# A graph transformer layer on one core: the rows of foreign edges left out of the gathers by an index over the table's end

## The chip, the cores and the metric

One core of one Trainium2 chip. The metric is the time of one execution on the device in microseconds (us), the median over several runs. The core has five engines that run side by side, each through its own list of instructions, and that wait for one another through semaphores: TensorE (PE; PEld are its weight loads), VectorE (DVE), ScalarE (ACT), GpSimd (POOL) and SyncE (SP), which only issues DMAs. 16 DMA engines move data between HBM and the on-chip memories.

## The reference

One layer of a graph transformer over 6250 nodes with 128 features and 100,000 edges, 8 heads of 16 features, 8 node types and 8 edge types. The edges are sorted by their target `dst`. Cut to what matters:

```python
k, q, v = (_decomp(x, node_type, comp, basis) for each of the three)      # a matrix for each node type
kt = einsum('nhi,thij->tnhj', k, relation_att)[edge_type, src]            # one row for each (type, source)
e = (q[dst] * kt).sum(-1) * relation_pri[edge_type] * scale
m = segment_max(e, dst);  ex = exp(e - m[dst]);  a = ex / segment_sum(ex, dst)[dst]
vt = einsum('nhi,thij->tnhj', v, relation_msg)[edge_type, src]
agg = segment_sum(a[..., None] * vt, dst)
out = relu(_decomp(agg, node_type, comp_a, basis_a) + x @ loop_weight + bias)
return layernorm(x + out)
```

## The kernel before

All nodes are padded to 49 blocks of 128. The kernel has three stages.

**Stage 1, the table.** For each block of nodes TensorE projects x (L1812), VectorE combines the bases by node type (L511, L514), TensorE turns the result (L1821) and multiplies it with the relations of all 8 edge types (`table_rows`, L1833), ScalarE copies the products into one of four staging slots (L1505), and SP stores the slot to `table` in HBM (L1138), 1 MB for a block. `table` has 6272 x 8 = 50,176 rows of 1 KB, one for each node and edge type; a row holds k and v as an edge of that type sees them. A slot can be filled again when its store has landed. Beside this, POOL prepares the edges: they are cut into 784 tiles of 128, and each tile into one item for every block of targets that it touches, 832 items in all, 26 groups of 32. An edge of a tile that belongs to another block than the item's gets no lane in the item's one-hot matrix, so it adds nothing, but its row is fetched. POOL loads the items' edges by seven indirect DMAs (L1331), works out `lanes` (block start minus target, L1352) and the row number `srcf` = src x 8 + edge type (L1354 to L1357), and signals `s_lanes_rows`; TensorE turns both (`turn_items`, L1795) through bank 0 of PSUM, in the blocks listed in `ITEMS_AT`, and VectorE copies them out (L584). Bank 0 also serves for turning x (L1770) and for the node-type products (L1782); each user waits until the one before has been copied out. Then POOL loads the items' keys (L1359), works out the carries (L1364 to L1378) and clears small tiles and at last `agg` (L1386); that clearing is the fifth count of `s_stage0`. After it POOL waits for the table's last store.

SP's list is written by hand. In the middle of the table's stores, ahead of that of block 41 (`QUERIES_AT`), `queries_in` (L1116 to L1126) waits for `s_stage0`, loads the query bases (L1119) and two chunks of x, and copies the first two groups' indices (L1087).

**Stage 2, the edges.** For each group POOL issues 32 gathers (L1402), each of 128 rows of `table` into `kv`, by the indices of one column of `idx_now`. `kv` holds two groups; a batch of four gathers waits until VectorE has weighed the batch two groups back (L764). The other engines follow batch by batch: ScalarE makes the one-hot matrices (L1576, L1583), TensorE turns them and fetches each edge's query (L1915, L1931), VectorE multiplies and reduces to scores (L656, L666), the maxima of each target run through scans (L700 to L754), VectorE weighs the values (L764), TensorE sums them by target (L1987), VectorE adds the sums to `agg` (L813). Before the first group, TensorE and VectorE also make the queries of all nodes (L1883, L639).

**Stage 3, the output.** For seven chunks of nodes: division by the sums, a last projection, ReLU, residual and layer norm, some 100 us.

Of the kernel before, what the change touches and what calls it, by code (L numbers as in the profile page):

```python
# [5 lines left out]
def graph_transformer_layer(  # L6
# [38 lines left out]
    ALU, ACT, AX = mybir.AluOpType, mybir.ActivationFunctionType, mybir.AxisListType  # L45

    P = 128
    N, D = x.shape
    E = src.shape[0]
    T, H, DK, _ = rel_att.shape  # L50
# [6 lines left out]
    NP = BLOCKS * P  # L57
# [18 lines left out]
    IPR = 7  # L76
# [4 lines left out]
    RW = 32  # L81
    RG = D // RW
    SLOTS = 4

    WR = 4
    WORK = 4 * P + 2 * 4 * P + 2 * 4 * D + WR * 4 * W + 2 * IH * P + 3 * IH * P
# [11 lines left out]
    with ctx:  # L98
        def sb(name, shape, dt=f32):
            return ctx.enter_context(nc.sbuf_tensor(name, shape, dt))  # L100
# [4 lines left out]
        def sem(name):  # L105
            return ctx.enter_context(nc.semaphore(name))
# [23 lines left out]
        kv = sb("kv", [P, 2 * G * 2 * D])  # L130
# [10 lines left out]
        idx_now = [sb(f"idx_now{r}", [P, G], i32) for r in range(2)]  # L141
# [22 lines left out]
        s1 = Space(kv, 2 * G * 2 * D)  # L164
# [3 lines left out]
        kvT = s1.take(2 * 2 * P).rearrange("p (r k n) -> p r k n", r=2, k=2)  # L168
        stage = s1.take(SLOTS * T * 2 * D).rearrange("p (s t f) -> p s t f", s=SLOTS, t=T)
        w1 = Space(work, WORK)  # L170
# [28 lines left out]
        rows3 = a0.take(TPR * 3 * P)  # L199
# [3 lines left out]
        irows = s0i.rearrange("p (c k e) -> p c k e", c=IPR, k=3)  # L203
        irow = s0i.rearrange("p (c f) -> p c f", c=IPR)
        lanes = a0.take(IPR * P).rearrange("p (c e) -> p c e", c=IPR)
        krow = a0.take(3 * ITEMS, 1).rearrange("p (k i) -> p k i", k=3)
        etf = tfl[:, 0:IPR * P].rearrange("p (c e) -> p c e", c=IPR)
        srcf = pairs[0][:, 0:IPR * P].rearrange("p (c e) -> p c e", c=IPR)
# [59 lines left out]
        s_lanes_rows = sem("s_lanes_rows")  # L268
# [18 lines left out]
        s_table_split = sem("s_table_split")  # L287
        s_table_stored = [sem(f"s_table_stored{r}") for r in range(SLOTS)]

# [10 lines left out]
        s_gathered = [[sem(f"s_gathered{r}_{b}") for b in range(NBATCH)] for r in range(2)]  # L300
# [55 lines left out]
        def slot_uses(slot):  # L356
            return len(range(slot, BLOCKS, SLOTS))

# [3 lines left out]
        def stage_of(n, g):  # L362
            return stage[:, n % SLOTS, :, :].rearrange("p t (k q c) -> p k t q c", k=2, q=RG)[:, :, :, g, :]

        def bank_of(g):
            return PB[4 + g][:, :].rearrange("p (k t c) -> p k t c", k=2, t=T)

        TILES_AT, STARTS_AT, BIAS_AT, QUERIES_AT = 4, 9, 24, BLOCKS - 8
        COLUMNS_AT = [13, 14, 16, 17, 19, 20, 21]
        ITEMS_AT = [34, 35, 37, 38]  # L370
        ITEM_TURNS = [(0, 0, 4), (0, 4, IPR), (1, 0, 4), (1, 4, IPR)]

        MX_SCAN, MX_CARRY, MX_TOP, MX_DIFF, MX = 2, 12, 17, 18, 20
# [44 lines left out]
        def query_terms(blocks):  # L418


            ch, c = (blocks - 1) // CB, (blocks - 1) % CB
            done = min(c1 for _, c1 in QGROUPS if c1 > c)
            return (ch * CB + done) * (NB - 1)
# [16 lines left out]
        def after(engine, s, base, per, k):  # L440


            if known(base) and base * per + k <= 0:
                return
            engine.wait_ge(s, base * per + k)
# [6 lines left out]
        def hold_apart(engine):  # L452


            engine.sem_inc(s_hold, 1)
# [3 lines left out]
        def _(dve):  # L459
# [104 lines left out]
            def bias_terms():  # L564

                dve.wait_ge(s_last_weights_loaded, 16 * 5)
                did(v.memset(ones3, 1.0))
                did(v.tensor_copy(bias_p[:, 0, :], bias_in))
                did(v.tensor_tensor(bias_in, bias_in, bias_p[:, 0, :], ALU.subtract))
                did(v.tensor_copy(bias_p[:, 1, :], bias_in))  # L570
                did(v.tensor_tensor(bias_in, bias_in, bias_p[:, 1, :], ALU.subtract))
                did(v.tensor_copy(bias_p[:, 2, :], bias_in))
                for k in range(3):
                    did(v.tensor_copy(bias3[32 * k:32 * k + 32, :], bias_p[32 * k:32 * k + 32, k, :]), "bias")

            def copy_items(i):

                a, k0, k1 = ITEM_TURNS[i]
                if i == 0:
                    dve.wait_ge(s_item_starts, 16)  # L580
                dve.wait_ge(s_items_turned, a * IPR + k1)
                turned = (neg_lane, rows_idx)[a][:, :].rearrange("e (p c) -> e c p", c=IPR)
                for k in range(k0, k1):
                    v.tensor_copy(turned[:, k, :], PB[0][:, (k - k0) * P:(k - k0 + 1) * P])\  # L584
                        .then_inc(s_items_copied, 1)
# [15 lines left out]
            for n_ in range(BLOCKS):  # L601
# [13 lines left out]
                if n_ == BIAS_AT:  # L615
                    bias_terms()
                if n_ in ITEMS_AT:
                    copy_items(ITEMS_AT.index(n_))

            last = BLOCKS - 1  # L620
            for g in range(2, RG):

                dve.wait_ge(s_table_product, last * RG + g + 1)
                after(dve, s_table_stored[last % SLOTS], last // SLOTS, 16, 0)
                v.tensor_copy(stage_of(last, g), bank_of(g)).then_inc(s_table_split, 1)
# [411 lines left out]
        def _(sp):  # L1037
# [90 lines left out]
            for n in range(BLOCKS):  # L1128
# [6 lines left out]
                if n == BLOCKS - 1:  # L1135
                    sp.wait_ge(s_table_split, 2)
                sp.wait_ge(s_table_copied, copied(n))
                sp.dma_start(table[n * P * T:(n + 1) * P * T, :].rearrange("(p t) f -> p t f", t=T),  # L1138
                             stage[:, n % SLOTS, :, :]).then_inc(s_table_stored[n % SLOTS], 16)

# [106 lines left out]
        def _(pool):  # L1247
            g_ = nc.gpsimd
# [39 lines left out]
            def did(ins):  # L1288

                n[0] += 1  # L1290
                ins.then_inc(s_chain, 1)
                pool.wait_ge(s_chain, n[0])
# [10 lines left out]
            for k in range(3):  # L1303
                pool.dma_start(bias_in[32 * k:32 * k + 1, :], bias.rearrange("(a d) -> a d", a=1))\
                    .then_inc(s_last_weights_loaded, 16)
            pool.wait_ge(s_setup, mark["tiles"])
            pool.dma_start(tile_blocks.rearrange("k (p c) -> p k c", c=TPR), fc[0:TROWS, 0:2, :])\
                .then_inc(s_tile_blocks_out, 16)
# [21 lines left out]
            for k in range(IPR):  # L1330
                pool.indirect_dma_start(  # L1331
                    out=irow[:, k, :], out_offset=None, in_=tile_rows,
                    in_offset=bass.IndirectOffsetOnAxis(ap=ic[:, 0, k:k + 1], axis=0)).then_inc(s_item_rows, 16)
# [20 lines left out]
            did(g_.tensor_copy(srcf, irows[:, :, 1, :]))  # L1354
            did(g_.tensor_copy(etf, irows[:, :, 2, :]))
            did(g_.tensor_scalar(srcf, srcf, float(T), None, ALU.mult))
            g_.tensor_tensor(srcf, srcf, etf, ALU.add).then_inc(s_lanes_rows, 1)  # L1357
            pool.wait_ge(s_item_keys, 32)
            pool.dma_start(krow, item_keys.rearrange("(a k) i -> a k i", a=1)).then_inc(s_item_keys, 16)  # L1359

# [32 lines left out]
            def gather(g, par, use):  # L1393
                after(pool, s_indices[par], use, 16, 16)
                for b in range(NBATCH):

                    after(pool, s_weighted, g - 2, NBATCH, b + 1)
                    hold_apart(pool)
                    for u in range(4):
                        i = b * 4 + u  # L1400
                        o = (par * G + i) * 2 * D
                        pool.indirect_dma_start(  # L1402
                            out=kv[:, o:o + 2 * D], out_offset=None, in_=table,
                            in_offset=bass.IndirectOffsetOnAxis(ap=idx_now[par][:, i:i + 1], axis=0))\
                            .then_inc(s_gathered[par][b], 16)

            gather(0, 0, 0)
            gather(1, 1, 0)
            with pool.Fori(1, GROUPS // 2) as it:
                gather(it * 2, 0, it)  # L1410
                gather(it * 2 + 1, 1, it)
# [349 lines left out]
        def _(pe):  # L1761
            t_ = nc.tensor

            def turn_x(ch, u):
                if u == 0:
                    pe.wait_ge(s_x_loaded[ch % 2], ch // 2 * 32 + 32)
                bank_free()
                c0, c1 = XU[u]
                for c in range(c0, c1):
                    mm = t_.transpose(PB[0][:, (c - c0) * P:(c - c0 + 1) * P], x_in[ch % 2][:, c * D:(c + 1) * D],  # L1770
                                      ident[:, :])
                mm.then_inc(s_x_turned, 1)
                bank0.append((s_xT_copied, ch * 2 + u + 1))
# [14 lines left out]
            def turn_items(i):  # L1788

                a, k0, k1 = ITEM_TURNS[i]  # L1790
                if i == 0:
                    pe.wait_ge(s_lanes_rows, 1)
                bank_free()
                for k in range(k0, k1):
                    t_.transpose(PB[0][:, (k - k0) * P:(k - k0 + 1) * P], (lanes, srcf)[a][:, k, :],  # L1795
                                 ident[:, :]).then_inc(s_items_turned, 1)
                bank0.append((s_items_copied, a * IPR + k1))
# [45 lines left out]
            for n in range(BLOCKS + 2):  # L1843
# [9 lines left out]
                if ch + 1 < CHUNKS:  # L1853
                    if at == 4:
                        coefficients(ch + 1)
                    if at == 5:
                        turn_x(ch + 1, 0)
                if n in ITEMS_AT:
                    turn_items(ITEMS_AT.index(n))
                if n == 2:  # L1860
# [310 lines left out]
```

## Time and profile before

| what | us |
|---|---|
| median of 3 runs (1347.71 to 1348.10) | 1347.79 |
| the profiled execution's own time | 1347.53 |
| its span, first to last instruction | 1344.9 |
| TensorE busy | 1048.6 |
| VectorE busy | 978.5 |
| POOL busy | 927.1 |
| ScalarE busy | 780.3 |
| POOL's 832 gathers, busy | 792.4 |

The profile shows one execution. An engine's busy time is the sum of its instructions' times without its waits; a share says nothing of which engine the others wait for. That is read from the chain of work that ended last, from the waits in front of a line's instructions, and from the times at which a stage's first and last instruction began. "issue" is time in which an engine waited for nothing that the profile shows. In a row of the timeline the first two numbers are start and duration in us, and the bracket gives the idle time ahead of it and what ended it.

### The profile page before, as it was taken

Reading aid. Unit: us, or ns where it says so; the run is one execution under the profiler, and the core shown is the slowest. Engines: PE = TensorE matmul, PEld = TensorE weight load, DVE = VectorE, ACT = ScalarE, POOL = GpSimd, SP = SyncE. Lnnn points to the kernel's source line nnn. Section 1 sums busy time; section 2 is a strip of 40 time slices with the busy share of each in tenths; the row PEclk is TensorE's granted clock in tenths of the full one; section 3 lists DMA queues with packets and bytes.
Section 4 is the critical chain, followed back from the end, with each engine's and each line's share of the span. In section 5 each row is a group of like instructions: output and inputs, shape, how many; then the busy total and the mean of one; then the engine's idle time right before and its main releaser. Section 6 shows DMA issues by size and latency. Waiting matters only on the chain.

```text
span 1344.9 us, 29677 instructions
## 1 busy us (share of the span) xinstructions
PE 1048.6 (78%) x6702; PEld 858.0 (64%) x6703; DVE 978.5 (73%) x2826; ACT 780.3 (58%) x2221; POOL 927.1 (69%) x962
## 2 busy tenths in 40 slices
PE   6999999778767777786767787777777767776797
PEld 3545554577667666676756676676666656765796
DVE  6797748777777677767767677676767767666876
ACT  3767757766656565655546565455665546664144
POOL 3575817777777777777777777777777777777341
PEclk9999989988888688878778888677988878888899
DMA  6989785444434444443444444444443344346475
GB/s 186 364 324 367 311 326 159 113 118 117 119 110 118 118 116 116 118 118 108 117 119 116 115 117 114 115 115 116 117 117 112 113 119 116 112 116 186 165 252 172
DMA packets 111867, 207.43 MB, mean 154 GB/s; under 512 B 23598, under 2 KB 75853, under 8 KB 104533
## 3 DMA queue, kind: packets, MB, share of 16 engines
q0 software_dynamic: 41680, 113.71, 29.9%
q1 hardware_dynamic: 68100, 91.79, 19.2%
q14 instruction: 142, 1.16, 0.3%
q10 hardware_dynamic: 1920, 0.36, 0.2%
q8 instruction: 25, 0.41, 0.1%
HBM read 146.99 MB, written 59.58 MB: 154 GB/s over the span
## 4 chain that ended last, share of the span: by engine, by line
POOL 34%; PE 24%; issue 20%; DVE 12%; DVEq 4%; DMA 3%; ACT 3%; POOLq 0%; SPq 0%; ACTq 0%
POOL kv L1402 34%; PE pb L1812 6%; PE pb L1833 3%; PE pb L1883 3%; DVE agg L813 3%; PE pb L1987 3%; DVEq L784 3%; PE pb L1931 2%; PE pb L2093 2%; DMA kv<-table,idx_now 2%; DVE work L764 1%; PE pb L1915 1%; ACT work L1576 1%; DVE kv L514 1%; DMA kv<-base_rows 1%
## 5 line engine op out<-in xcount | busy, mean ns | idle before, releaser
L1402 POOL DMA_INDIRECT kv<-table,idx_now x832 | 792.4, 952 | 285.3 <-issue 248.1
L813 DVE TENSOR_TENSOR agg<-agg,pb 128x136 f32 x832 | 240.6, 289 | 204.2 <-issue 74.7
L1987 PE MATMUL pb<-work,onehot 128*128 128x136 f32 x1664 | 321.6, 324 | 77.2 <-DVE agg L813 47.2
L1987 PEld LDWEIGHTS pb<-work,onehot 128*128 128x128 f32 x1664 | 267.7, 225 | 97.3 <-issue 76.5
L1931 PE MATMUL pb<-q_all,work 128*128 x1664 | 266.8, 312 | 1.2 <-ACT work L1589 0.4
L1589 ACT ACTIVATE work<-pb 128x512 f32<-128x512 f32 x208 | 123.5, 594 | 232.3 <-PE pb L1915 231.5
L1576 ACT ACTIVATE work<-lane,neg_lane 128x128 f32<-128x128 f32 x800 | 252.9, 389 | 0.0
L1931 PEld LDWEIGHTS pb<-q_all,work 128*128 128x128 f32 x1664 | 242.9, 223 | 8.5 <-issue 7.4
L1915 PE MATMUL pb<-ident,onehot 128*128 128x128 f32 x832 | 152.9, 313 | 55.1 <-ACT onehot L1583 52.1
L656 DVE TENSOR_TENSOR work<-kv,pb 128x512 f32<-128x512 f32 x208 | 142.1, 683 | 69.9 <-DMA kv<-table,idx_now 49.9
L1915 PEld LDWEIGHTS pb<-ident,onehot 128*128 128x128 f32 x832 | 106.7, 158 | 78.8 <-ACT onehot L1583 73.3
L666 DVE TENSOR_REDUCE work<-work 128x32 f32<-128x512 f32 x208 | 141.2, 679 | 0.3
L764 DVE TENSOR_TENSOR work<-kv,pb 128x512 f32<-128x512 f32 x200 | 135.9, 680 | 0.9
L1583 ACT ACTIVATE onehot<-work 128x512 f32<-128x512 f32 x200 | 125.9, 630 | 14.7
L1505 ACT ACTIVATE kv<-pb 128x512 f32<-128x512 f32 x194 | 100.2, 602 | 40.5 <-PE pb L1833 40.5
L1612 ACT ACTIVATE pb<-work 128x32 f32<-128x32 f32 x200 | 42.9, 215 | 133.4 <-DVE run_top L751 77.5
L1812 PE MATMUL pb<-work,kv 128*128 128x512 f32 x196 | 107.3, 632 | 3.3 <-DVE kv L514 3.2
L514 DVE SCALAR_TENSOR_TENSOR kv<-pb,onehot,kv 128x128 f32<-128x128 f32 x294 | 80.3, 341 | 0.5 <-PE pb L1812 0.5
L1951 PE MATMUL pb<-ident,work 128*1 128x128 f32 x104 | 20.9, 338 | 70.8 <-DVE work L701 70.7
L1960 PE MATMUL pb<-ones,end_out 1*128 1x1 f32 x208 | 39.3, 306 | 35.7 <-DVE end_out L728 35.7
L1960 PEld LDWEIGHTS pb<-ones,end_out 1*128 1x128 f32 x208 | 37.1, 264 | 44.5 <-DVE end_out L728 44.5
L1833 PE MATMUL pb<-onehot,kv 32*128 32x256 f32 x784 | 60.4, 406 | 0.5 <-ACT kv L1505 0.5
(230 smaller groups left out, 1204.0 us busy)
## 6 DMA issues: line engine op xcount, KB each, us to landing
table<-kv SPq DMA_DIRECT2D x49, 1024.0 KB, 5.6
kv<-table,idx_now POOLq DMA_INDIRECT x832, 2.9
onehot<-coef_rows SPq DMA_DIRECT2D x4, 1024.0 KB, 5.4
seg<-item_bias SPq DMA_DIRECT2D x52, 64.0 KB
kv<-base_rows SPq DMA_DIRECT2D x7, 448.0 KB, 5.4
kv<-in_x_dram SPq DMA_DIRECT2D x8, 384.0 KB, 5.6
pair<-in_x_dram SPq DMA_DIRECT2D x24, 128.0 KB
base_rows<-pair SPq DMA_DIRECT2D x24, 128.0 KB
```

Source lines behind the costliest of these rows:

```text
L656: v.tensor_tensor(prod[:, b % 2, :, :], rows_of(par, b)[:, :, 0:D], PB[2 + b % 2][:, :].rearrange("p (u d) -> p u d", u=4), ALU.mult)\
L666: v.tensor_reduce(sc[:, :, l0:l0 + 4].rearrange("p h l -> p l h"), prod[:, b % 2, :, :].rearrange("p u (h k) -> p u h k", h=H), AX.X, ALU. ...
L764: v.tensor_tensor(w[:, :, 0:D].rearrange("p u (h k) -> p u h k", h=H), rows.rearrange("p u (h k) -> p u h k", h=H), weights_of(b).unsqueez ...
L813: v.tensor_tensor(a, a, PB[banks[i // 2 % len(banks)]][:, (i % 2) * 256:(i % 2) * 256 + W], ALU.add).then_inc(s_added, 1)
L1402: pool.indirect_dma_start(out=kv[:, o:o + 2 * D], out_offset=None, in_=table, in_offset=bass.IndirectOffsetOnAxis(ap=idx_now[par][:, i:i + ...
L1576: square = a_.activation(sq[:, u, :], lane[:, :], ACT.Square, bias=neg_lane[:, bass.ds(g * G + b * 4 + u, 1)])
L1583: a_.activation(onehot[:, o:o + 4 * P], sq[:, :, :].rearrange("p u e -> p (u e)"), ACT.Relu, bias=1.0, scale=-1.0).then_inc(s_one_hot, 1)
L1589: a_.activation(spread[:, b % 2, :, :].rearrange("p u e -> p (u e)"), PB[0][:, :], ACT.Copy)\
L1812: t_.matmul(PB[2 + half][:, :], xT[:, c * P:(c + 1) * P], Bkv[:, 2 * half:2 * half + 2, :, :].rearrange("p b k d -> p (b k d)"), start=Tru ...
L1915: mm = t_.transpose(PB[0][:, u * P:(u + 1) * P], onehot[:, o:o + P], ident[:, :])
L1931: mm = t_.matmul(PB[2 + b % 2][:, u * D:(u + 1) * D], spread[:, b % 2, u, :], q_all[:, bass.ds(blks[u] * D, D)], start=True, stop=True)
L1987: mm = t_.matmul(PB[banks[k % len(banks)]][:, u * 256:u * 256 + W], onehot[:, o:o + P], wv[:, b % WR, h * 2 + u, :], start=True, stop=True)
```

## The change

Edges of an item's tile that belong to another block than the item's get a row number that is raised by `SKIP` = 50,176, the number of rows of the table, so that it lies over the table's end. The gathers are given the last valid row number as a limit, and rows over it are left out; their places in `kv` keep what was there. So that this is always a number, the part of `kv` that stage 1 doesn't use is cleared once. An edge is foreign when its lane value is over 0 or under -127; the first edge of each tile is not looked at and always fetched. The turns of lanes and row numbers move from blocks 34, 35, 37 and 38 to blocks 36, 37, 39 and 40.

```diff
+    SKIP = NP * T
...
+        skipped = rows3[:, 0:IPR * (P - 1)].rearrange("p (c e) -> p c e", c=IPR)
...
-        ITEMS_AT = [34, 35, 37, 38]
+        ITEMS_AT = [36, 37, 39, 40]
...
+            did(g_.memset(kv[:, s1.at:], 0.0))
             pool.wait_ge(s_setup, mark["tiles"])
...
-            g_.tensor_tensor(srcf, srcf, etf, ALU.add).then_inc(s_lanes_rows, 1)
+            did(g_.tensor_tensor(srcf, srcf, etf, ALU.add))
+
+            for foreign, limit in ((ALU.is_gt, 0.0), (ALU.is_lt, float(1 - P))):
+                did(g_.tensor_scalar(skipped, lanes[:, :, 1:P], limit, float(SKIP), foreign, ALU.mult))
+                ins = g_.tensor_tensor(srcf[:, :, 1:P], srcf[:, :, 1:P], skipped, ALU.add)
+                if foreign == ALU.is_gt:
+                    did(ins)
+            ins.then_inc(s_lanes_rows, 1)
...
-                            in_offset=bass.IndirectOffsetOnAxis(ap=idx_now[par][:, i:i + 1], axis=0))\
-                            .then_inc(s_gathered[par][b], 16)
+                            in_offset=bass.IndirectOffsetOnAxis(ap=idx_now[par][:, i:i + 1], axis=0),
+                            bounds_check=NP * T - 1, oob_is_err=False).then_inc(s_gathered[par][b], 16)
```

POOL's list between the row numbers and the load of the items' keys, before (`onehot` holds `srcf`, `agg` holds `lanes` and `skipped`):

```order
L1354 CAST onehot<-agg 128x896 [waits s_chain]
L1355 CAST onehot<-agg 128x896 [waits s_chain]
L1356 TENSOR_SCALAR onehot<-onehot 128x896 [waits s_chain]
L1357 TENSOR_TENSOR onehot<-onehot 128x896 [waits s_chain]
L1359 DMA agg<-item_keys 1x16x168 [waits s_item_keys]
L1364 MEMSET carries 1x1 [waits s_item_keys]
```

The same place in POOL's list now:

```order
L1358 CAST onehot<-agg 128x896 [waits s_chain]
L1359 CAST onehot<-agg 128x896 [waits s_chain]
L1360 TENSOR_SCALAR onehot<-onehot 128x896 [waits s_chain]
L1361 TENSOR_TENSOR onehot<-onehot 128x896 [waits s_chain]
L1364 TENSOR_SCALAR agg<-agg 128x889 [waits s_chain]
L1365 TENSOR_TENSOR onehot<-onehot,agg 128x7x127 [waits s_chain]
L1364 TENSOR_SCALAR agg<-agg 128x889 [waits s_chain]
L1365 TENSOR_TENSOR onehot<-onehot,agg 128x7x127 [waits s_chain]
L1370 DMA agg<-item_keys 1x16x168 [waits s_item_keys]
L1375 MEMSET carries 1x1 [waits s_item_keys]
```

Four steps have come in, and the signal that the rows are ready, the load of the keys and all that POOL does behind it stand after them.

TensorE's list around the first turn of the lanes before, in block 34 (`pb<-ident,agg` is the turn):

```order
L1821 MATMUL pb<-ident,kv 128x128
L1812 MATMUL pb<-work,kv 128x512 [waits s_terms]
L1795 MATMUL pb<-ident,agg 128x128 [waits s_xT_copied,s_lanes_rows]
L1795 MATMUL pb<-ident,agg 128x128 x3
L1833 MATMUL pb<-onehot,kv 128x256 [waits s_table_copied,s_kvT_copied]
```

And now, in block 36, where L1781 is the turn of x:

```order
L1832 MATMUL pb<-ident,kv 128x128
L1823 MATMUL pb<-work,kv 128x512 [waits s_terms]
L1781 MATMUL pb<-ident,kv 128x128 [waits s_xT_copied]
L1781 MATMUL pb<-ident,kv 128x128 x2
L1806 MATMUL pb<-ident,agg 128x128 [waits s_xT_copied,s_lanes_rows]
L1806 MATMUL pb<-ident,agg 128x128 x3
L1844 MATMUL pb<-onehot,kv 128x256 [waits s_table_copied,s_kvT_copied]
```

The turn now stands right behind another use of bank 0 and waits for that one's copy.

## Rows read from the trace of the kernel before

**Rows 1.** Page, parts 1 and 4: busy engines, and the chain by engine

```profile
PE 1048.6 (78%) x6702; PEld 858.0 (64%) x6703; DVE 978.5 (73%) x2826; ACT 780.3 (58%) x2221; POOL 927.1 (69%) x962
...
POOL 34%; PE 24%; issue 20%; DVE 12%; DVEq 4%; DMA 3%; ACT 3%; POOLq 0%; SPq 0%; ACTq 0%
```

**Rows 2.** Line L1402: ns min/median/max, then idle before it (us, times)

```profile
L1402 POOL DMA_INDIRECT kv<-table,idx_now x832: 946/949/1233, 195.8 to 1240.5; - x167
...
  issue: 248.1, 814
  DMA table<-kv: 32.0, 1
  DVE work L764: 5.2, 17
```

**Rows 3.** POOL's timeline: first gather, two at a batch's edge, last

```profile
195.76 1.08 POOL L1402 DMA_INDIRECT kv<-table,idx_now  x1 [32.01 <-DMA table<-kv]
...
280.27 0.95 POOL L1402 DMA_INDIRECT kv<-table,idx_now  x1 [0.30 <-issue]
281.52 0.95 POOL L1402 DMA_INDIRECT kv<-table,idx_now  x1 [0.30 <-issue]
...
1240.53 0.95 POOL L1402 DMA_INDIRECT kv<-table,idx_now  x1 [0.30 <-issue]
```

**Rows 4.** VectorE's timeline: first and last product with gathered rows, of 208

```profile
244.47 0.69 DVE L656 TENSOR_TENSOR work<-kv,pb 128x512 f32<-128x512 f32 x1 [0.35 <-PE pb L1931]
...
1249.33 0.69 DVE L656 TENSOR_TENSOR work<-kv,pb 128x512 f32<-128x512 f32 x1
```

**Rows 5.** POOL's timeline in stage 1: the setup

```profile
4.14 0.56 POOL L1276 DMA_DIRECT2D tile_rows<-in_dst_dram  x1
...
31.22 0.70 POOL L1307 DMA_DIRECT2D tile_blocks<-onehot  x1 [13.14 <-DVE onehot L538]
...
111.26 1.68 POOL L1346 TENSOR_TENSOR neg_lane<-agg 128x889 f32<-128x889 f32 x1
...
113.20 3.24 POOL L1348 TENSOR_SCALAR neg_lane<-neg_lane 128x896 f32<-128x896 f32 x1
116.74 0.62 POOL L1349 DMA_DIRECT2D item_bias<-neg_lane  x1 [0.30 <-POOL neg_lane L1348]
...
123.01 2.47 POOL L1356 TENSOR_SCALAR onehot<-onehot 128x896 f32<-128x896 f32 x1
125.56 2.08 POOL L1357 TENSOR_TENSOR onehot<-onehot 128x896 f32<-128x896 f32 x1
...
158.12 5.64 POOL L1386 MEMSET agg<- 128x6664 f32 x1
```

**Rows 6.** SP's timeline: stores up to block 40, query bases, stores from 41

```profile
130.30 34.65 SPq L1138 DMA_DIRECT2D table<-kv  x11
165.00 0.43 SPq L1119 DMA_DIRECT2D onehot<-in_L_gnn_w_basis_q_dram  x1
...
171.56 18.91 SPq L1138 DMA_DIRECT2D table<-kv  x8
```

**Rows 7.** Line L1138, the table's stores: issue to landing

```profile
DMA to landing us min/median/max: 3.8/5.6/8.7
```

**Rows 8.** Windows near stage 1's end: engines' busy us, PEclk, DMA share, GB/s

```profile
170.00:175.00 5.00, 5.00 (x35) 2.38 (x37) 3.46 (x13) 3.98 (x9) 0.00 (x0) 1.00 1.11 373
175.00:180.00 5.00, 5.00 (x41) 2.50 (x34) 3.02 (x12) 3.32 (x8) 0.00 (x0) 1.00 1.00 419
```

**Rows 9.** TensorE's timeline, two item turns; ScalarE's, copies of banks

```profile
133.10 0.60 PE L1795 MATMUL pb<-ident,agg 128*128 128x128 f32 x4
...
136.74 0.49 PE L1795 MATMUL pb<-ident,agg 128*128 128x128 f32 x3
...
155.02 0.60 ACT L1484 ACTIVATE kv<-pb 128x512 f32<-128x512 f32 x1 [0.25 <-PE pb L1770]
156.07 2.06 ACT L1505 ACTIVATE kv<-pb 128x512 f32<-128x512 f32 x4 [0.46 <-PE pb L1833]
```

## The prediction, made before the changed kernel ran

> **What bounds the kernel now.** I read the page first: TensorE is busy for 78% of the span and VectorE for 73%, so neither is full, and in the chain POOL has 34% and "issue" 20% [rows 1]. Both belong to one line, L1402, the 832 gathers. The line's own answer comes next: a gather takes 0.949 us, "issue" adds up to 248.1 us over 814 of them, that is 0.30 us each, and the waits put down to VectorE are 17 times 0.30 us, which is the same gap under another name [rows 2]. The only real wait is the one ahead of the first gather, 32.0 us for the table's last store [rows 2, 3]. From 195.76 us to 1241.48 us POOL then issues one gather each 1.257 us [rows 3]: a stage of 1046 us with one bound, POOL's time for a gather.
>
> Is another engine close behind? VectorE takes its first product from the gathered rows at 244.47 us and its last at 1249.33 us [rows 4]. The first is 48.7 us behind the first gather, the last only 8.8 us behind the last one. The computing engines thus took 39.9 us less for the 208 batches than POOL, and catch it up. So a change of the gather's time, or of the time of the first gather, passes to the end one for one, up to a gain of about 40 us; behind the last gather stand 103 us that the change doesn't touch.
>
> Two things decide: when the first gather starts, and what one costs.
>
> **The first gather: four more steps in POOL's setup.** Ahead of the key load stand two TENSOR_SCALARs of two ALU steps over 889 columns and two additions. The same form over 896 columns takes 3.24 us; additions and subtractions of this size 1.68 to 2.08 us; between two such steps lie 0.08 us [rows 5]. Sum: 2 x 3.21 + 2 x 1.88 + 4 x 0.08 = 10.5 us (10.1 to 10.9). All that follows on POOL moves by it, up to the clearing of agg, which ended at 158.12 + 5.64 = 163.76 us [rows 5] and will end at 174.3 us.
>
> POOL itself has cover for this, the 32.0 us. SyncE has none. It loads the query bases in the middle of the table's stores, between block 40 and block 41, and that load waits until agg is cleared (queries_in). Before, SP came to it at 165.00 us, 1.24 us after the clearing, so nobody waited; store 41 left at 171.56 us behind the seven small issues [rows 6]. Now SP stands for 10.5 - 1.24 = 9.3 us, and store 41 leaves at about 180.8 us. Queued behind it are the other seven table stores, and since there are four staging slots, ScalarE can't copy block 45 before store 41 has landed. The stores can move closer together, but not much: a store lands 3.8 us after its issue at the earliest [rows 7], and 1.049 MB take 2.5 us at the 419 GB/s of a stretch in which the DMA engines were full, or 2.8 us at the 373 GB/s just before it [rows 8]. Store 41 lands at 184.6 us, the last of eight at 184.6 + 7 x 2.5 = 202.1 us, or + 7 x 2.8 = 204.2 us. The first gather started at 195.76 us, so it starts 6.4 to 8.5 us later. Bounds: 0 if something takes the lateness up, 9.3 us if all passes. I take 7.5 us.
>
> **The turns of the item numbers, two blocks later.** Lane numbers and rows were ready at 125.56 + 2.08 = 127.6 us [rows 5] and now at 138.1 us. TensorE came to the first turn at 133.10 us and to the second, one block on, at 136.74 us [rows 9]; two blocks on, without those two turns (0.60 and 0.49 us), it is 139.3 us, so that wait stays empty by 1.2 us. But blocks 36, 39 and 40 also use bank 0 for x or for the type products, and each turn there now waits until ScalarE has copied the bank: 0.60 us [rows 9], up to some 2.7 us if ScalarE is in a block's four copies (2.06 us, [rows 9]). Three or four such waits are 2 to 10 us on an engine that has 5.00 of 5.00 us busy in this stage [rows 8]. I cost them at nothing, because the stores from 41 on already stand 9.3 us: the later of the two counts, not their sum. Without that cover they would be the start's lateness themselves.
>
> **The clearing of the rest of kv.** 4480 of 6664 columns of the clearing above, 3.8 us, at some 18 us, where POOL waits 13.14 us for VectorE [rows 5]. Nothing.
>
> **One gather.** By the reference's dst, 48 tiles straddle a block's edge; in their 96 items 6,096 rows of 106,496 get the index over the end, 5.7%. The other 736 gathers lose no row, but have the check.
>
> The limit sits in a register that POOL's sequencer writes ahead of each gather. At a batch's start a register operation and a wait already stand there, and the gather at 281.52 us has the same 0.30 us ahead of it as the others [rows 3]. The sequencer does this while the gather before is worked on: 0, and 191 more such starts in the loop with no other gap leave me no second end.
>
> The check of 128 indices isn't in the trace. A second ALU step on POOL costs 3.24 - 2.47 = 0.77 us for 896 columns [rows 5], 0.86 ns a column. The 128 indices lie in 128 partitions of one column: handled together they cost 0.86 ns a gather, 0.7 us in all; one after the other 0.11 us a gather, 92 us in all. I take 0.7 us, as a direct DMA of 128 rows takes 0.62 us against 0.56 us for one row [rows 5]: POOL doesn't go through rows slowly there.
>
> A row left out saves its descriptors: at the direct DMA's 0.06 us / 128 = 0.47 ns a row, 2.9 us in all. The gather costs 0.949 - 0.56 = 0.39 us more than the one-row DMA; were all of that per row, 3.04 ns, it would be 18.5 us, and with the whole 0.949 us per row 45 us. The lower end is 0, if a row left out costs as much as a row fetched. I take 2.9 us: the same work, descriptors for 128 rows, is nearest.
>
> The Trainium skill's page DMA: Bandwidth & Descriptors, section "Anatomy of one DMA", says that many descriptors can be emitted before their cost shows. By that rule the rows left out save about nothing; the direct pair agrees with it [rows 5], the gather's dearer 0.949 us neither bears it out nor refutes it. By the rule the sum is 1355.7 us, by the gather's 3.04 ns a row 1337 us.
>
> **The sum.** The profiled execution took 1347.53 us, 0.26 us under the median. 1347.53 + 7.5 + 0.7 - 2.9 = 1352.8 us; I say 1353. With start and small terms at their ends it is 1351 to 1361.
>
> **Rivals.**
> - *Rows cost POOL their share, and the gain outweighs the late start.* For it: a gather takes 0.33 us more than a direct DMA of as many rows, and something in it must grow with the rows. Against: reading the indices is fixed work that a row over the end still needs. 1347.5 + 7.5 + 0.7 - 18.5 = 1337 us; at the far end of 45 us 1311 us.
> - *The check goes row by row.* It is paid on 106,496 rows and saves on 6,096, so from 0.1 ns a row (11 us) it decides the outcome. For it: a gather is dearer than a direct DMA, so the rows may be gone through one by one. Against: the direct pair. At the full 0.86 ns 1347.5 + 7.5 + 92 - 2.9 = 1444 us, at a third of it 1383 us.
> - *A branch for each row.* The loop's work doubles: 832 x 0.39 us = 324 us more, 1677 us. The Trainium skill's GPSIMD Engine Reference, section 3.1, puts data-dependent branching at about 12 cycles an element; my estimate from that is 1.28 us a gather, and no run here shows it.
> - *The late start is taken up* (the clearing no longer comes last for SP, or the stores catch up), and the gather stays as it is: 1347.5 + 0.7 - 2.9 = 1345.3 us.
>
> **How the numbers follow.** Forecast 0.37, rows saved 0.27, check row by row 0.24, late start taken up 0.08, branch 0.04. About 0.2% (2.7 us) can be told from no change here. Faster: nearly all of the second case and a little of the fourth, 0.26. Same: the rest of the fourth and the edges of the first two, 0.11. Slower: 0.63. The range goes down to 1332 us (the second case at its own price and some 5 us more) and up to 1425 us (the third at three quarters of its price); outside lie the far ends of both and the branch, under 0.2. The likeliest case's own range is 1351 to 1361 us.
>
> **What would show it.** The mean gather on L1402 (0.949 us) and the gap (0.30 us): unchanged but for some 96 shorter ones in the forecast, longer in all 832 if the check costs. SP's issue of the query bases, at 174 us instead of 165, and eight stores close behind each other until the first gather at 202 to 204 us; if the first gather comes before 199 us, the start's step is wrong. If gathers at the block edges take 0.2 us less, the price of a row was missed. TensorE's waits on ScalarE in blocks 36, 39 and 40 should appear and not reach the end.

## The result and the profile after

The changed kernel takes 1393.0 us (median of 8 runs, 1390.47 to 1394.33), the kernel before 1348.36 us beside it: ratio 1.0327, 95% interval 1.0316 to 1.0338. It is slower by 44.6 us. The profiled execution took 1393.16 us with a span of 1390.7 us, against 1347.53 us and 1344.9 us before.

Three parts of the profile's page of the changed kernel: busy time of each engine, the DMA queue of the gathers (packets, MB, share of 16 engines), and the chain that ended last, by engine.

```profile
PE 1057.8 (76%) x6702; PEld 864.0 (62%) x6703; DVE 980.6 (71%) x2826; ACT 781.9 (56%) x2221; POOL 983.3 (71%) x967
...
q0 software_dynamic: 41680, 107.50, 27.4%
...
POOL 52%; PE 18%; issue 18%; DVE 5%; POOLq 2%; ACT 2%; DMA 1%; DVEq 1%; SPq 0%; ACTq 0%
```

Busy time hardly changes on TensorE, VectorE and ScalarE; on POOL it grows by 56.2 us with only five instructions more, and POOL's part of the chain goes from 34% to 52% [rows 1]. The lines of the gathers, now L1413, answer to [rows 2]:

```profile
L1413 POOLq MOVE  x832: 29/29/38, 198.0 to 1269.8; - x167
L1413 POOL DMA_INDIRECT kv<-table,idx_now x832: 994/999/1329, 198.8 to 1285.8; - x167
...
  issue: 250.4, 822
  DMA table<-kv: 28.0, 1
...
  DVE work L659: 97.7, 65
```

A gather's median went from 949 to 999 ns. The gap did not change: 250.4 us over 822 times is still 0.30 us each. The last line is the other side of it: VectorE's products now stand 97.7 us in all for gathered rows, 49.9 us before. POOL's timeline shows the first gather, three in the middle (items 302, 303 and 304, in which 0, 126 and 1 rows are left out), and the last one; it answers to [rows 3].

```profile
198.78 1.15 POOL L1413 DMA_INDIRECT kv<-table,idx_now  x1 [28.04 <-DMA table<-kv]
...
594.02 1.00 POOL L1413 DMA_INDIRECT kv<-table,idx_now  x1 [0.30 <-issue]
595.32 1.00 POOL L1413 DMA_INDIRECT kv<-table,idx_now  x1 [0.30 <-issue]
596.63 1.00 POOL L1413 DMA_INDIRECT kv<-table,idx_now  x1 [0.30 <-issue]
...
1285.75 1.00 POOL L1413 DMA_INDIRECT kv<-table,idx_now  x1 [0.30 <-issue]
```

The gather that leaves out 126 of its 128 rows takes as long as its neighbours. Over all of them, the 736 gathers that leave nothing out have a mean of 1.003 us and the 96 that do 1.004 us.

These rows split the loss. The first gather starts 198.78 - 195.76 = 3.0 us later. From first to last start pass 1086.97 us instead of 1044.77 us, 42.2 us more, or 50.8 ns on each of 831 periods. Behind the last gather's start stand 1390.7 - 1285.75 = 105.0 us instead of 104.4 us. 3.0 + 42.2 + 0.6 = 45.8 us, the difference of the spans.

The start, in POOL's timeline of the setup [rows 5]:

```profile
18.01 3.85 POOL L1309 MEMSET kv<- 128x4480 f32 x1
...
126.93 3.23 POOL L1364 TENSOR_SCALAR agg<-agg 128x889 f32<-128x889 f32 x1
130.25 1.90 POOL L1365 TENSOR_TENSOR onehot<-onehot,agg 128x889 f32<-128x889 f32 x1
132.23 3.22 POOL L1364 TENSOR_SCALAR agg<-agg 128x889 f32<-128x889 f32 x1
135.53 1.89 POOL L1365 TENSOR_TENSOR onehot<-onehot,agg 128x889 f32<-128x889 f32 x1
...
141.05 0.09 POOL L1375 MEMSET carries<- 1x1 f32 x1 [3.06 <-DMA agg<-item_keys]
...
165.10 5.64 POOL L1397 MEMSET agg<- 128x6664 f32 x1
```

The four added steps take from 126.93 to 137.42 us, 10.5 us. But the clearing in the last line comes only 6.98 us later than before. The next two pieces are SyncE's queue (stores up to block 40, query bases, stores from 41; it answers to [rows 6]) and, from the view of waits, the line for its wait on the clearing (us in total, times, longest).

```profile
129.51 37.37 SPq L1141 DMA_DIRECT2D table<-kv  x11
170.77 0.38 SPq L1122 DMA_DIRECT2D onehot<-in_L_gnn_w_basis_q_dram  x1
...
174.75 17.29 SPq L1141 DMA_DIRECT2D table<-kv  x8
```

```profile
SPq L1122 <- POOL agg L1397: 3.9, 1, 3.9
```

SyncE comes to the query bases at 129.51 + 37.37 = 166.9 us, stands 3.9 us until the clearing ends at 165.10 + 5.64 = 170.74 us, and the next store leaves at 174.75 us instead of 171.56 us. The same standstill shows in the windows of the stage's end [rows 8] as a DMA system that runs dry and fills again:

```profile
170.00:175.00 5.00, 5.00 (x41) 2.74 (x41) 3.47 (x14) 3.21 (x9) 0.74 (x1) 1.00 0.60 177
175.00:180.00 5.00, 5.00 (x32) 2.34 (x34) 3.27 (x13) 4.13 (x10) 0.00 (x0) 1.00 1.08 417
```

From 170 to 175 us 177 GB/s move instead of 373; in the next window 417. TensorE is busy throughout both.

TensorE's timeline has the turns of the item numbers [rows 9]. In blocks 36, 39 and 40 they now wait for ScalarE to copy the bank:

```profile
140.09 0.63 PE L1806 MATMUL pb<-ident,agg 128*128 128x128 f32 x4 [0.67 <-ACT kv L1495]
...
151.36 0.66 PE L1806 MATMUL pb<-ident,onehot 128*128 128x128 f32 x4 [0.48 <-ACT onehot L1502]
...
156.35 0.55 PE L1806 MATMUL pb<-ident,onehot 128*128 128x128 f32 x3 [0.69 <-ACT kv L1495]
```

Three waits of 0.5 to 0.7 us, 1.84 us together; SyncE comes to the query bases 1.9 us later than before [rows 6], and its stand for the clearing covers that. Last, VectorE's first and last product [rows 4]:

```profile
247.29 0.69 DVE L659 TENSOR_TENSOR work<-kv,pb 128x512 f32<-128x512 f32 x1 [0.42 <-PE pb L1942]
...
1292.93 0.69 DVE L659 TENSOR_TENSOR work<-kv,pb 128x512 f32<-128x512 f32 x1
```

The last product comes 7.2 us behind the last gather, before 8.8 us: the slower POOL is followed somewhat more closely.

### The profile page after: what moved, and what is told of

The parts are those of the page before. It is cut to its first block, busy times and chain, and to the rows that moved or that the text cites. A ratio compares the mean times of both kernels' runs of the same rounds, so it can differ in the third digit from the quotient of the medians.

```text
span 1390.7 us, 30515 instructions
## 1 busy us (share of the span) xinstructions
PE 1057.8 (76%) x6702; PEld 864.0 (62%) x6703; DVE 980.6 (71%) x2826; ACT 781.9 (56%) x2221; POOL 983.3 (71%) x967
## 3 DMA queue, kind: packets, MB, share of 16 engines
q0 software_dynamic: 41680, 107.50, 27.4%
## 4 chain that ended last, share of the span: by engine, by line
POOL 52%; PE 18%; issue 18%; DVE 5%; POOLq 2%; ACT 2%; DMA 1%; DVEq 1%; SPq 0%; ACTq 0%
POOL kv L1413 52%; PE pb L1823 6%; PE pb L1894 3%; PE pb L1844 3%; PE pb L2104 2%; POOLq L1413 1%; DVE kv L517 1%; DMA kv<-base_rows 1%; PE pb L1998 1%; PE pb L1832 1%; DVE agg L816 1%; PE pb L1942 1%; DVEq L787 1%; PE pb L2099 1%; PE pb L1883 0%
## 5 line engine op out<-in xcount | busy, mean ns | idle before, releaser
L1413 POOL DMA_INDIRECT kv<-table,idx_now x832 | 834.8, 1003 | 281.2 <-issue 250.4
L1998 PE MATMUL pb<-work,onehot 128*128 128x136 f32 x1664 | 326.7, 328 | 118.1 <-DVE agg L816 84.5
L1942 PE MATMUL pb<-q_all,work 128*128 x1664 | 270.1, 314 | 0.3 <-DVE q_all L642 0.2
L1942 PEld LDWEIGHTS pb<-q_all,work 128*128 128x128 f32 x1664 | 246.6, 226 | 9.4 <-issue 7.6
L659 DVE TENSOR_TENSOR work<-kv,pb 128x512 f32<-128x512 f32 x208 | 142.3, 684 | 115.7 <-DMA kv<-table,idx_now 97.7
```

Of the source, the lines that this page charges most:

```text
L659: v.tensor_tensor(prod[:, b % 2, :, :], rows_of(par, b)[:, :, 0:D], PB[2 + b % 2][:, :].rearrange("p (u d) -> p u d", u=4), ALU.mult)\
L1413: pool.indirect_dma_start(out=kv[:, o:o + 2 * D], out_offset=None, in_=table, in_offset=bass.IndirectOffsetOnAxis(ap=idx_now[par][:, i:i + ...
L1942: mm = t_.matmul(PB[2 + b % 2][:, u * D:(u + 1) * D], spread[:, b % 2, u, :], q_all[:, bass.ds(blks[u] * D, D)], start=True, stop=True)
L1998: mm = t_.matmul(PB[banks[k % len(banks)]][:, u * 256:u * 256 + W], onehot[:, o:o + P], wv[:, b % WR, h * 2 + u, :], start=True, stop=True)
```

## The experiments

All times stand beside runs of the kernel before on the same chip: 1348.31 us for the first four, 1344.44 us (one run) for the next four, 1349.39 us for the last three. Kernels that ran once, on different chips, are compared by the duration of their gathers. The question: are the 50 ns the price of the comparison, of the left-out rows, or of the register write; do they go by the row or by the instruction; and what made the start cheaper than forecast?

**The limit alone, and the setup alone.** `e1_check_only` is the kernel before with the limit on its gathers and no index raised.

```diff
-                            in_offset=bass.IndirectOffsetOnAxis(ap=idx_now[par][:, i:i + 1], axis=0))\
-                            .then_inc(s_gathered[par][b], 16)
+                            in_offset=bass.IndirectOffsetOnAxis(ap=idx_now[par][:, i:i + 1], axis=0),
+                            bounds_check=NP * T - 1, oob_is_err=False).then_inc(s_gathered[par][b], 16)
```

> The kernel before with the limit alone on its gathers: no index is raised, no step is added to POOL's setup, and no row is left out. Theory (the check is paid by every gather, rows over the end or not): gathers of 1.00 us instead of 0.949, the gap still 0.30 us, the first gather at about 195.8 us as before, time 1348.4 + 832 x 0.0506 = 1390.5 us. Rival (rows left out are what costs, or the late start): gathers stay at 0.949 us and the time at 1348 us.

Measured: 1390.47 us, ratio 1.031 (1.0284 to 1.0337). Its gathers' line and its DMA queue:

```profile
L1402 POOL DMA_INDIRECT kv<-table,idx_now x832: 995/1002/1392, 196.3 to 1283.9; - x167
```

```profile
q0 software_dynamic: 41680, 113.71, 28.8%
```

With no row left out and all 113.71 MB moved, a gather is as dear as in the changed kernel. So the limit alone brings 42 of the 44.6 us (38 to 45 us by the interval).

`e2_setup_only` is the opposite half: the whole change without the limit; the four steps run and add 0.0.

```diff
-                did(g_.tensor_scalar(skipped, lanes[:, :, 1:P], limit, float(SKIP), foreign, ALU.mult))
+                did(g_.tensor_scalar(skipped, lanes[:, :, 1:P], limit, 0.0, foreign, ALU.mult))
...
-                            bounds_check=NP * T - 1, oob_is_err=False).then_inc(s_gathered[par][b], 16)
+                            .then_inc(s_gathered[par][b], 16)
```

> The changed kernel without the limit, and with 0 added to foreign edges' row numbers instead of the size of the table, so that all rows are fetched: only the setup is left (four steps, the clearing of kv, the later turns). Theory: the start is the smaller part, first gather at 198.8 us instead of 195.8, gathers of 0.949 us, time 1348.4 + 3.0 = 1351.4 us. Rival (forecast's step): first gather 7.5 us later, 1356 us. Second rival: the lateness is made up for further on, 1348 us.

Measured: 1349.79 us, ratio 1.0013 (1.0003 to 1.0023), so 1.5 to 1.8 us slower. Line L1413, and SyncE's issue behind the clearing and store 41:

```profile
L1413 POOL DMA_INDIRECT kv<-table,idx_now x832: 942/946/1337, 199.6 to 1242.0; - x167
```

```profile
171.26 0.38 SPq L1122 DMA_DIRECT2D onehot<-in_L_gnn_w_basis_q_dram  x1
...
175.26 17.61 SPq L1141 DMA_DIRECT2D table<-kv  x8
```

The first gather starts 3.8 us later than in [rows 3], in place of the 7.5 us of the prediction. In this profile the gathers are 3 ns shorter than before, which gives 2.4 us back until the last one; that is about what a gather's median differs by from one profile to the next. 42.2 us for the limit and 1.5 us for the setup give 43.6 us of 44.6: the two halves add up, as far as an interval of some 3 us to either side on the first can show.

**The register write, or the comparison?** `e3_bound_once` writes the limit into a register once, ahead of the loop.

```diff
+            bound = nc.alloc_register(pool.engine, "bound")
+            nc.reg_mov(bound, NP * T - 1)
...
+                            bounds_check=bound, oob_is_err=False).then_inc(s_gathered[par][b], 16)
```

> As the kernel with the limit alone, but POOL's register with the limit is written once ahead of all gathers instead of 832 times. Theory (the check itself costs): gathers stay at 1.00 us, 1390 us. Rival (the 832 register writes of 29 ns cost, as the busy span may hold them): 21 to 50 ns of each gather go away, 0.95 to 0.97 us, 1348 to 1366 us.

```profile
L1405 POOL DMA_INDIRECT kv<-table,idx_now x832: 997/1002/1307, 196.6 to 1283.8; - x167
```

1389.93 us. The 832 MOVE rows are gone and the gather still takes 1002 ns. The register writes cost nothing that the gather shows.

**Rows left out.** `e4_half_out` is the changed kernel with the rows of edges 64 to 127 of every item left out, whatever their block; half of the edges are missing from its output.

```diff
-            for foreign, limit in ((ALU.is_gt, 0.0), (ALU.is_lt, float(1 - P))):
...
+            ins = g_.tensor_scalar(srcf[:, :, P // 2:P], srcf[:, :, P // 2:P], float(SKIP), None, ALU.add)
```

> The changed kernel, but instead of the foreign edges' rows, those of edges 64 to 127 of every item lie over the end, in all 832 gathers (the output lacks these edges). Theory (a row left out saves POOL nothing): gathers of 1.00 us all the same, 1.308 us from one to the next, only the bytes moved by the gathers are halved; about 1391 us. Rival (a row left out saves its descriptors): 64 x 0.47 ns = 0.03 us less a gather at the direct DMA's price, 1366 us; 64 x 3.04 ns = 0.19 us less at the gather's own, 1230 us or where the other engines end. Second rival (leaving out costs): more than 1.00 us.

```profile
L1409 POOL DMA_INDIRECT kv<-table,idx_now x832: 994/998/1447, 198.5 to 1284.8; - x167
```

```profile
q0 software_dynamic: 41680, 59.40, 16.2%
```

1389.98 us. Half of the gathers' bytes are gone, none of the 41680 packets, and 1 to 4 ns of a gather. The packets do not count rows, though: in `e9_drop_pad` below, two gathers of 128 rows less are 41680 - 41584 = 96 packets less, 48 for each gather. Nor are the bytes of a row left out all gone: 53,248 rows of 1 KB are 54.53 MB, and the queue moves 54.31 MB less than the 113.71 MB above, so by estimate some 4 bytes a row still move (of rows never asked for, in `e7_half_rows_check` below, the whole is gone: 113.71 - 59.19 = 54.52 MB). A row left out saves traffic and no time on POOL: even at 4 ns for 64 rows, the change's 6,096 rows would be worth 0.4 us.

`e5_check_err` has the limit as in the first experiment, with an index over the end counted as an error rather than left out.

```diff
+                            bounds_check=NP * T - 1, oob_is_err=True).then_inc(s_gathered[par][b], 16)
```

> As the kernel with the limit alone, but an index over the limit would be an error and not be left out; there is none. Theory (comparing the indices costs, whatever follows from it): gathers of 1.00 us, 1390 us. Rival (the way in which rows are left out costs, not the comparison): 0.949 us, 1348 us.

```profile
L1402 POOL DMA_INDIRECT kv<-table,idx_now x832: 1011/1015/1278, 196.6 to 1295.0; - x167
```

1398.37 us. So it isn't the leaving out that costs: the mode that leaves nothing out is 13 ns dearer still, 66 ns over a gather without a limit. That it would be dearer I had not expected, and its cause stays open.

**By the row or by the instruction?** Two pairs ask for fewer rows, each without and with the limit: `e6_half_rows` and `e7_half_rows_check` for 64, `e10_quarter_rows` and `e11_quarter_check` for 32. The other rows' edges are missing from their outputs; kv is cleared once, as in the changed kernel.

```diff
+            did(g_.memset(kv[:, s1.at:], 0.0))
...
-                            out=kv[:, o:o + 2 * D], out_offset=None, in_=table,
-                            in_offset=bass.IndirectOffsetOnAxis(ap=idx_now[par][:, i:i + 1], axis=0))\
+                            out=kv[0:P // 2, o:o + 2 * D], out_offset=None, in_=table,
+                            in_offset=bass.IndirectOffsetOnAxis(ap=idx_now[par][0:P // 2, i:i + 1], axis=0))\
```

> The kernel before with gathers of 64 rows (edges 0 to 63 of each item) instead of 128, without a limit; the other half of kv keeps what was there. It gives what a row costs POOL that is never asked for. Theory A (a gather's time grows with its rows): at 0.47 ns a row 0.92 us a gather, 1322 us; at 3.04 ns a row 0.75 us, 1185 us or where the other engines end. Theory B (a gather costs by the instruction): 0.949 us, 1348 us.

> Gathers of 64 rows with the limit, all rows in range. Theory A (the check goes row by row, 0.39 ns a row): 0.025 us more a gather than the same kernel without the limit. Theory B (the check costs by the instruction): 0.05 us more.

> The kernel before with gathers of 32 rows, without a limit; the rest of kv keeps what was there. By 0.949 us at 128 rows and 0.897 at 64 (0.81 ns a row): 0.871 us, if a gather is a fixed part and an even price for a row. If the price came in steps of 64 rows: 0.897 us.

> Gathers of 32 rows with the limit, all in range. The limit cost 0.05 us at 128 rows and 0.04 at 64. If it is a fixed part of 0.027 us and 0.2 ns a row: 0.033 us over the same kernel without it. If it is all fixed and the difference between 0.05 and 0.04 comes from the run: 0.04 to 0.05 us. If it is in proportion to the rows: 0.013 us.

Measured: 1311.33, 1340.21, 1285.98 and 1317.94 us. The gathers of the four, in this order:

```profile
L1403 POOL DMA_INDIRECT kv<-table,idx_now x832: 893/897/1332, 195.6 to 1201.2; - x167
```

```profile
L1403 POOL DMA_INDIRECT kv<-table,idx_now x832: 932/937/1309, 197.5 to 1233.0; - x167
```

```profile
L1403 POOL DMA_INDIRECT kv<-table,idx_now x832: 852/860/1287, 195.7 to 1173.1; - x167
...
  DVE work L764: 23.8, 60
```

```profile
L1403 POOL DMA_INDIRECT kv<-table,idx_now x832: 907/912/1152, 197.3 to 1211.7; - x167
```

the DMA queue of the second, and the queue and the chain that ended last, by engine, of the third:

```profile
q0 software_dynamic: 28368, 59.19, 15.9%
```

```profile
q0 software_dynamic: 28368, 31.93, 10.1%
...
PE 37%; DVE 23%; issue 21%; DVEq 10%; ACT 6%; DMA 1%; ACTq 1%; SPq 0%
```

The times of a pair differ by 29 us at 64 rows and by 32 us at 32, while 832 gathers longer by 40 and 52 ns are 33 and 43 us. So the times are no measure of the limit here: without it, POOL's part of the chain is 16% at 64 rows and nothing at 32, where POOL itself begins to wait for VectorE (60 times, 23.8 us, of which 60 x 0.30 = 18 us are the usual gap). A longer gather is not passed on whole in these, and the gathers' own times are compared.

| rows asked for | median without limit | with limit | difference |
|---|---|---|---|
| 128 | 949 ns | 1002 ns | 53 ns |
| 64 | 897 ns | 937 ns | 40 ns |
| 32 | 860 ns | 912 ns | 52 ns |

By the row, the difference would fall from 53 to 27 and 13 ns. It doesn't fall with the rows. The pair of 64 alone did not settle it, as 40 ns lies between a half and the whole; the pair of 32 does. Why the middle one is over 10 ns lower stays open: it is more than the 3 to 4 ns by which like gathers of 128 rows differ from one profile to the next (946 to 949 ns in four without the limit, 998 to 1002 ns in four with it). The price belongs to the instruction. What POOL does in that time no run shows.

The columns also give the price of a row that is asked for: 52 ns for 64 rows less and 37 ns for another 32 without the limit, 65 and 25 ns with it, 0.8 to 1.2 ns a row, on a remainder of some 0.82 us (860 ns less 32 such rows). The expectations for the rows missed: without the limit 64 rows took 897 ns, not 920, 750 or 949, and 32 rows 860 ns, not 871 or 897. A row left out by its index is not a row never asked for: with the limit, and with half of the gathers' bytes moved in both, 64 rows never asked for take 65 ns and 13,312 packets away (28368 left), 64 rows left out at most 4 ns and no packet. The packets are not what POOL's time follows: gathers of 64 and of 32 rows have 28368 both, and the shorter one still takes 25 to 37 ns less. It follows the rows that the instruction names.

**What decides the start.** `e8_turns_back` is `e2_setup_only` with the turns of the item numbers where they were before.

```diff
-        ITEMS_AT = [36, 37, 39, 40]
+        ITEMS_AT = [34, 35, 37, 38]
```

> The setup alone (four steps, clearing of kv, 0 added, no limit), but with the item turns in blocks 34, 35, 37 and 38 as before. Row numbers are ready at about 137.4 us, and TensorE comes to the first turn at 133 us. Theory (TensorE then stands 4 us in block 34, but not in blocks 36, 39 and 40, and SP's wait for the clearing of agg decides the start all the same): first gather within 1 us of the 199.6 us with the turns moved. Rival (TensorE's waits decide the start): it differs by 2 us or more.

TensorE's timeline at the first turn, the window behind it (engines' busy us, then granted clock, DMA share, GB/s), SyncE's query bases and the store behind them,

```profile
138.70 1.12 PE L1806 MATMUL pb<-ident,agg 128*128 128x128 f32 x4 [5.00 <-POOL onehot L1365]
139.75 2.09 PE L1844 MATMUL pb<-onehot,kv 32*128 32x256 f32 x16
...
145.51 1.15 PE L1844 MATMUL pb<-onehot,kv 32*128 32x256 f32 x16
```

```profile
139.00:144.00 5.00, 5.00 (x24) 2.73 (x23) 1.09 (x5) 2.06 (x4) 3.38 (x4) 0.50 0.02 5
```

```profile
173.35 0.43 SPq L1122 DMA_DIRECT2D onehot<-in_L_gnn_w_basis_q_dram  x1
...
180.72 17.99 SPq L1141 DMA_DIRECT2D table<-kv  x8
```

and POOL's clearing:

```profile
164.73 5.64 POOL L1397 MEMSET agg<- 128x6664 f32 x1
```

1358.08 us, the first gather at 204.66 us. TensorE stands 5.00 us for the added steps and then runs at a granted clock of 0.50 (1.2 GHz) for the window behind it: 16 small matmuls take 2.09 us instead of 1.15 us. The blocks come later, store 41 with them, and the first gather 5.0 us later than with the turns two blocks on (199.61 us): the rival came true. Here the clearing ends at 170.4 us and SyncE comes to it at 173.35 us, so nobody waits for it: SyncE goes on at the later of TensorE's blocks and POOL's clearing. That accounts for 2.1 us (173.35 against 171.26). The other 3.4 us, up to store 41 (180.72 against 175.26), lie in SyncE's seven small issues, 7.37 us here. They took 6.56 us in the kernel before, where SyncE hadn't stood either, and 4.00 and 3.98 us in `e2_setup_only` and the changed kernel, where it had; no run varies the stand alone. The edit of the turns is what kept the first gather's lateness to some 3 to 4 us. The time of this one run is 13.6 us above the one run of the kernel before on its chip; the first gather's 8.9 us [rows 3] are most of that, and the rest stays open.

**Work that can go.** `e9_drop_pad` is the kernel before without its last two gathers, items 830 and 831, which are padding alone.

```diff
+        def batch_of(g, b):
+            return 2 if known(g) and g == GROUPS - 1 and b == NBATCH - 1 else 4
...
-                    for u in range(4):
+                    for u in range(batch_of(g, b)):
```

> The kernel before without its last two gathers: the items 830 and 831 are made of padding alone, whose node isn't in the output. Theory (a gather costs 0.9 us by the instruction and little by the row, so only a gather that isn't issued saves): POOL's stage is 2 x 1.257 = 2.5 us shorter and the time 1 to 2.5 us, that is 0.1 to 0.2%, shorter. Rival (the last batch waits for the work ahead of it on VectorE, not for its gathers: its product began 4.9 us after the gathers had landed): no difference.

The last gather in POOL's timeline, the last product in VectorE's, and the gathers' DMA queue:

```profile
1237.94 0.95 POOL L1405 DMA_INDIRECT kv<-table,idx_now  x1 [0.30 <-issue]
```

```profile
1248.41 0.69 DVE L659 TENSOR_TENSOR work<-kv,pb 128x512 f32<-128x512 f32 x1
```

```profile
q0 software_dynamic: 41584, 113.45, 29.4%
```

1348.88 us, ratio 0.9996 (0.9985 to 1.0006): no difference that can be told, though a gain of up to 2 us lies in the interval. The last gather starts 2.6 us earlier than in [rows 3], but the last product only 0.9 us [rows 4], as VectorE still has the batches ahead of it to do. In this profile, time saved at the gathers' very end is thus not worth what time over their whole length is. None of these kernels that compute the whole layer is faster than the kernel before.

## Why the prediction was right and wrong

It said slower, 1353 us, in a range of 1332 to 1425; 1393.0 us lies in the range, and 32 us above the likeliest case's own 1351 to 1361. (The upper end of that does not come out of its terms: 1347.53 + 9.3 + 0.7 = 1357.5 us.) The loss has the size of the check rival (1383 us at a third of its price, 1444 us at the whole), but not its mechanism. That the time lies in the range is therefore luck: the range reached so far up for a price by the row, and the price is by the instruction.

- **The bound of stage 2** held. POOL's 42.2 us reached the end in full, and what stands behind the last gather changed by 0.6 us. The limit that it set on a gain, some 40 us, was not touched by the change, but is too low: with 32 rows the last gather starts 67 us earlier than in [rows 3], and 63 us of it reach the end in that one run.
- **The check** is the step that failed: 0.7 us in the prediction, 42 us measured. I bounded it by the rows of ALU work, 0.86 ns for 128 indices together or 0.11 us one after the other, and took the lower end because a direct DMA hardly grows with its rows. Both ends were a price for comparing numbers. The pairs of 64 and 32 rows show a price for the form of the instruction, 40 to 53 ns with no trend over the rows. The rows before held a hint that I misread: a gather takes 0.33 us more than a direct DMA of as many rows [rows 2, 5], and I held that something in it must grow with the rows. By the columns above, at most 128 x 1.2 ns = 0.15 us of a gather does, so most of the 0.33 us is a price of the form too, which neither of my ends allowed for.
- **Rows left out**: 2.9 us forecast, at most 0.4 us measured. This step failed too, by little: a row left out was taken to save its descriptors' work, and it is worth at most 4 ns for 64 rows. The Trainium skill's page DMA: Bandwidth & Descriptors, section "Anatomy of one DMA", says that many descriptors can be emitted before their cost shows. By that rule the term is about nothing, and the 998 ns with half of the rows left out agree. For rows that are not asked for, the traces put 0.8 to 1.2 ns on each, small against 0.95 us but not nothing. Why a row left out saves POOL nothing and a row not asked for does stays open; neither the bytes nor the packets tell it.
- **The branch for each row**: The Trainium skill's GPSIMD Engine Reference, section 3.1, has about 12 cycles an element for data-dependent branching. My estimate from it was 1.28 us a gather. The runs show 0.05 us, and no growth with the elements: the comparison is not paid in that way.
- **The first gather**: the wait was seen, its size was not, 3.0 us instead of 7.5. The four steps took the 10.5 us, and SyncE waits for the clearing as forecast, at 170.77 us instead of 174. But three things took up part of the lateness: POOL's setup ran 0.8 us earlier; the wait for the keys shrank by 2.8 us, to 3.06 us (3.52 us in `e2_setup_only`), though the steps stand ahead of the keys' load; and SyncE's issues from the query bases to store 41 took 3.98 us instead of 6.56 us. So store 41 left 3.2 us late instead of 9.3, and the first gather came at 198.78 us, under the 199 us that the prediction had set as its own mark for this step being wrong. That all seven issues would run at the old pace and the keys at the old latency was assumed without a word.
- **The turns** came out as costed: 1.84 us of waits for the bank, just under the 2 to 10 us and not added to the start. What I had not priced is the other side, that without the move the start would be 5 us later still.
- **Clearing of kv, register writes**: nothing, as costed; the first lies at 18.01 us ahead of POOL's wait for VectorE, the second was taken away without effect.

## What to carry to other kernels

Where one engine's instruction paces a stage, price every new option on it as a fixed cost for each instruction first, and multiply by the count: 50 ns were 42 us here. What an option saves is to be read at the unit that is paid: leaving rows out took away bytes, and POOL's time goes by the instructions and the rows that they name. A late start is not passed on in full when the steps behind it have waits of their own; look for the slack in each before adding it up.

## What the runs showed of the hardware

- A limit on an indirect gather costs POOL 53, 40 and 52 ns an instruction at 128, 64 and 32 rows; counting an index over the end as an error instead, 66 ns at 128 rows.
- Rows that are left out take bytes away but no packets: 41680 packets at 113.71, 107.50 and 59.40 MB, and the gather's time stays within 4 ns. Gathers of 64 and of 32 rows have equally many packets (28368), and differ by 25 to 37 ns.
- A gather of 1 KB rows takes 949, 897 and 860 ns for 128, 64 and 32 of them: most of it is fixed, and the gap of 0.30 us ahead of each comes on top.
- SyncE's seven small issues ahead of store 41 take 3.98 and 4.00 us where SyncE stood 3.9 us before them, and 6.56 and 7.37 us where it did not.
- After a wait of 5.00 us TensorE came back at a granted clock of 0.50 (1.2 GHz), and lost about 0.9 us on one group of 16 matmuls (2.09 us against 1.15).
